# Cross-attention in a decoder layer: value products of two or three key tiles issued together, context copied out one slot earlier

**Trace summary.** The page is one execution under the profiler, slowest core; times in us unless marked ns, Lnnn a source line. Parts: engine busy times, 40 slices in busy tenths (PEclk is TensorE's granted clock), DMA queues, the critical chain, the costliest instruction groups (busy, mean ns, idle before and its releaser), DMA issues. The chain is left out here.

```text
span 1395.3 us, 19615 instructions
## 1 busy us (share of the span) xinstructions
PE 1222.6 (88%) x6456; PEld 704.5 (50%) x6456; DVE 768.3 (55%) x1427; ACT 589.7 (42%) x1017; POOL 683.2 (49%) x601
## 2 busy tenths in 40 slices
PE   3497787884799999999999999999999799999990
PEld 3254545453455545555545555555555356666660
DVE  6576767654444575455774556654557354433325
ACT  3355464663244464444544444543444322222222
POOL 0033332342056777566868577686677921311112
PEclk8597989796799999999999999999999999999995
DMA  5590000001000010000010000000002641211105
GB/s 185 177 318 26 1 1 0 0 26 34 13 0 1 0 37 12 1 1 0 1 48 31 1 1 1 24 32 1 1 0 65 232 139 32 77 44 42 42 27 181
DMA packets 33130, 64.79 MB, mean 46 GB/s; under 512 B 4349, under 2 KB 22526, under 8 KB 32768
## 3 DMA queue, kind: packets, MB, share of 16 engines
q1 hardware_dynamic: 23328, 32.41, 7.3%
q10 hardware_dynamic: 6304, 22.76, 5.1%
q0 software_dynamic: 3408, 8.46, 1.7%
HBM read 53.06 MB, written 28.51 MB: 58 GB/s over the span
## 5 line engine op out<-in xcount | busy, mean ns | idle before, releaser
L662 POOL TENSOR_TENSOR acc<-acc,PX 128x1024 f32<-128x1024 f32 (+1 forms) x176 | 418.7, 2379 | 138.9 <-ACT PX L926 132.2
L926 ACT ACTIVATE PX<-PS 128x1024 f32<-128x1024 f32 (+1 forms) x208 | 212.3, 1025 | 269.6 <-PE PS L1741 263.0
L1392 DVE TENSOR_REDUCE mxp<-PS 128x2 f32<-128x804 f32 x256 | 241.9, 989 | 131.0 <-PE PS L1656 130.8
L1752 PE MATMUL PS<-PX,V 128*64 128x512 f32 (+1 forms) x832 | 222.8, 621 | 2.2 <-ACT PX L926 1.1
L598 POOL TENSOR_SCALAR_AFFINE_SELECT A<-A 128x128 f32<-128x128 f32 x256 | 86.0, 348 | 221.7 <-ACT A L806 219.3
L1810 PE MATMUL PS<-W,XBT 128*128 x312 | 149.5, 603 | 1.1 <-ACT XBT L958 0.8
L806 ACT ACTIVATE A<-PS 128x512 f32<-128x512 f32 (+3 forms) x256 | 99.4, 436 | 97.0 <-PE PS L1550 89.9
L711 POOL DMA_INDIRECT Y<-yb,goal_u x39 | 38.3, 982 | 190.7 <-DVE yb L1458 190.0
L1550 PE MATMUL PS<-qT,kT 128*128 128x512 f32 (+3 forms) x256 | 88.3, 420 | 26.9 <-ACT A L806 21.7
L1741 PEld LDWEIGHTS PS<-QH,KH 64*128 64x128 f32 (+1 forms) x416 | 38.3, 181 | 145.5 <-issue 87.6
L1741 PE MATMUL PS<-QH,KH 64*128 64x512 f32 (+1 forms) x416 | 102.9, 491 | 2.5 <-ACT PX L926 1.3
(11 more groups left out here) (275 smaller groups left out, 2126.9 us busy)
## 6 DMA issues: line engine op xcount, KB each, us to landing
W<-in_w SPq DMA_DIRECT2D x24, 512.0 KB, 5.3
XB<-XG ACTq DMA_DIRECT2D x39, 130.0 KB, 2.1
yl<-Y SPq DMA_DIRECT2D x8, 512.0 KB, 6.8
X<-in_x SPq DMA_DIRECT2D x1, 2048.0 KB, 11.9
out<-X SPq DMA_DIRECT2D x8, 256.0 KB, 2.1
xt_raw<-in_xt SPq DMA_DIRECT2D x3, 512.0 KB, 4.7
c_raw<-in_ctxt SPq DMA_DIRECT2D x6, 200.0 KB, 2.4
c_raw<-in_ctxt SPq DMA_DIRECT2D x12, 100.0 KB, 2.5
```

The source lines that it names most:

```text
L662: ins = pool.tensor_tensor(sums[0:r], sums[0:r], PX[0:r, (NL * p + t) % NP, :, :], ALU.add)
L926: act.activation(PX[0:r, u % NP, :, :], PS[0:r, score_buffer(u):score_buffer(u) + 2, :], ACT.Exp, scale=XD ** -0.5)\
L1392: dve.tensor_reduce(mxp[:, p % 2, :, v % NT, v // NT:v // NT + 1].rearrange("p a o -> p (a o)"), PS[:, k:k + 2, 0:BW], AX, ALU.max)\
L1752: mm = pe.matmul(PS[rows, 4, :], V[0:LROWS[j], j, P * p + XD * half:P * p + XD * half + XD], PX[0:LROWS[j], u % NP, half, :], start=(j == ...
```

**Old kernel.**

| what | value |
|---|---|
| median of 3 runs | 1397.64 us (1395.01 to 1398.87) |
| the profiled execution | 1397.12 us, span 1395.3 us |
| PE busy | 1222.6 us, 88% of the span |
| DVE / ACT / POOL busy | 768.3 / 589.7 / 683.2 us |
| value products, L1752 | 832 records, 222.8 us busy |
| scores, L1741 | 4 groups of 416 records, 350.8 us busy |

**Reference program.**

```python
def _L0_xattn_ref(x, context, Wq, Wk, Wv, Wo, bo):
    q = (x @ Wq).reshape(B, S, HEADS, DIM_HEAD).transpose(0, 2, 1, 3)
    k = (context @ Wk).reshape(B, L, HEADS, DIM_HEAD).transpose(0, 2, 1, 3)
    v = (context @ Wv).reshape(B, L, HEADS, DIM_HEAD).transpose(0, 2, 1, 3)
    attn = jnp.einsum('bhsd,bhld->bhsl', q, k) * scale
    attn = jax.nn.softmax(attn, axis=-1)
    out = jnp.einsum('bhsl,bhld->bhsd', attn, v)
    out = out.transpose(0, 2, 1, 3).reshape(B, S, INNER)
    return out @ Wo + bo
```

**Patch.** Value products leave the slot after their tile. For p of 1 to 3 they are issued in slots 2, 4, 6, 8 and 10 (two tiles each) and 12 (three tiles); none is issued in slots 0, 1, 3, 5, 7, 9 and 11. For p = 0 they mostly stay, with pairs in slots 7, 10 and 12 and none in slots 0, 6 and 9. A pair's last tiles no longer go into the next pair's slot 0, so `ocopy` moves from slot 1 to slot 0. The second `wo` moves from slot 8 to slot 9 where `op` comes from the same batch.

```diff
             steps = []
             if p >= 1 or not first:
                 ob, op = (0, p - 1) if p >= 1 else (-1, PAIRS - 1)
+                if j == 0:
+                    steps += [(ob, ("ocopy", op))]
                 if j == 1:
-                    steps += [(ob, ("ocopy", op)), (ob, ("total", op)), (ob, ("hout", op, 0))]
+                    steps += [(ob, ("total", op)), (ob, ("hout", op, 0))]
...
-                if j in (7, 8):
-                    steps += [(ob, ("wo", op, j - 7))]
+                second = 9 if p >= 1 else 8
+                if j in (7, second):
+                    steps += [(ob, ("wo", op, 0 if j == 7 else 1))]
...
+        VALUES_FIRST = {1: [0], 2: [1], 3: [2], 4: [3], 5: [4], 7: [5, 6], 8: [7], 10: [8, 9], 11: [10], 12: [11, 12]}
+        VALUES_LATER = {2: [0, 1], 4: [2, 3], 6: [4, 5], 8: [6, 7], 10: [8, 9], 12: [10, 11, 12]}
...
-                        if j == 0 and u >= 1:
-                            values_t(b, u - 2)
-                            values_t(b, u - 1)
-                        elif j == 0 and not first:
-                            values_t(b - 1, U - 2)
-                            values_t(b - 1, U - 1)
-                        elif 1 <= j < NL - 1:
-                            values_t(b, u - 1)
+                        for t in (VALUES_LATER if p >= 1 else VALUES_FIRST).get(j, []):
+                            values_t(b, NL * p + t)
...
             cross_attention(B - 1, False, False)
-            values_t(B - 1, U - 2)
-            values_t(B - 1, U - 1)
```

**Estimate beforehand.** TensorE was taken to bound the kernel in the slots. Per pair -0.4 + 0.86 + 0.35 = +0.8 us, in some eleven pairs +9; with p = 0 and the last pair, 1397.6 + 9 + 2.5 - 1 = 1408 us, range 1400 to 1416.

**Effect.** The kernel now needs 1.1% more time.

The changed kernel took 1411.19 us (median of 4 runs, 1408.72 to 1413.09) against 1397.02 us for the kernel before: a ratio of 1.0109 with a 95% interval of 1.0089 to 1.0129, so it is slower by about 14 us. The four runs of each do not overlap (1395.01 to 1398.87 us before). The profiled execution took 1408.72 us, 11.6 us more than that of before.

What follows compares the result with a forecast made beforehand.

Steps and rivals of the forecast that it cites:

- The free product in slot 11: Slot 11, p of 1 to 3: without its value product TensorE idles about 1.0 us; 0.86 us moves to slot 12.
- QL: Slot 0: `total` must wait for QL, 0.35 us a pair; `v` waits some 1.3 us in three batches.
- Fewer switches: Five slots (0, 3, 5, 7, 9) save about 0.15 us each; net gain about 0.4 us per pair after slot 12.
- the new group in slot 12: Slot 12, between two runs of scores: the added group of value products costs some 0.35 us, by estimate.
- the step out of slot 0: Slot 0 without value products: `total` waits for QL, 0.35 us a pair; for p = 0 `v` waits, +2 to +3 us.
- a group less and a group more: Per pair, slot 0 loses a group, saving about 0.15 us; slot 12 gains one, costing some 0.35 us.
- The last pair: The last pair, which has no successor, gains about 1 us.
- The strongest way to the other side: Removed groups save 0.35 us on both sides, MR and QL copies run earlier: near 1391 us; faster by over 0.3%: 0.10.

**Why the prediction was right in its total, and where it missed.**

The forecast was 1408 us, range 1400 to 1416 us, with slower as the likely side; 1411.2 us was measured. The total was right partly by luck: one cost of some 8 us was missing from it, one of some 7.5 us that it did have came to about 1 us, and another price holds only in company.

**Main cause.** TensorE, which bounds the cross-attention (busy for 717.3 of its 740.1 us before), waits 24.0 us longer there (46.8 against 22.8 us idle). Two moves make it. Leaving slot 11 without a value product gave waits of 11.1 us in eleven places for MR, which ScalarE copies out of the `mrow` product and the next pair's first scores read; with that product alone put back the changed kernel took 1399.1 instead of 1411.2 us. Moving the second `wo` product to slot 9 gave 12.1 us of waits for VectorE's addition into X; with that alone put back it took 1403.3 us. With both put back it took 1390.2 us, 6.5 us less than the kernel before.

**The free product in slot 11: right, with a condition.** The forecast said that the scores of the next pair could not start earlier, so that TensorE would idle about 1.0 us in each of some eleven places. It idled up to 1.0 us in eleven. It priced this at 0.86 us a pair, 9.5 us; put back in the changed kernel it was worth 12.1 us, and 13.1 us where the second `wo` product was back too. But moved alone in the kernel before, it made 10.5 us of waits and left the time where it was (1397.2 against 1396.0 us). There the wait for VectorE's `pos` ahead of the `q` product fell from 4.8 to 2.8 us, other waits by 2.3 us, and the falls of the clock, 5.1 us, went, so that the cross-attention grew only by 3.0 us in the profiled execution. Its mean granted clock was 0.932 to 0.937 in all ten runs, against 0.927 to 0.933 before. That the shorter wait on `pos` is what kept the clock up is argued from the rows, as the fall came right behind that wait before; it was not tried by itself.

**QL: right.** QL is the low part of the `q` product, which VectorE writes before it frees the bank for the next product. The forecast had waits for it of 0.35 us a pair ahead of `total` and some 1.3 us in three batches ahead of `v`. The trace has 3.0 us in eleven places (0.27 us each) and 4.2 us in three (1.4 us each).

**Fewer switches: right in kind, somewhat low in size.** Fewer switches between kinds of product were to save 0.4 us in each of eleven pairs, 4.4 us, and small savings besides. TensorE's busy time in the cross-attention fell by 717.3 - 712.8 = 4.5 us while the falls of the clock inside it rose from 5.1 to 6.9 us, so the work itself shrank by some 6 us. The forecast counted five groups that disappear per pair (slots 0, 3, 5, 7 and 9) and left out the one in slot 1; at its own 0.15 us that is 1.7 us more, 6.1 us in all. Its 0.35 us for the new group in slot 12 had no row, but the trace after bears it out: the last score product ahead of the group of three starts at 652.13 us, the second one behind it at 655.52 us. Less two of the 0.23 us steps at which score products follow each other, 2.93 us are left, 0.35 us more than three times 0.86 us. The Trainium skill's page "TensorEngine Tiling (Array Packing)", section "Key Properties", says that a change of the tiling mode drains TensorE. The rows agree that a group has a fixed cost: a value product alone takes 1.01 us and the second of two together 0.86 us. That the drain is this cost is not shown.

**The step that was missing: `wo` in slot 9.** The sum had no term for the move of the second `wo` product from slot 8 to slot 9. Slot 9 already held `xt`, `ft` or `counts` in some pairs, all through the same PSUM bank, and VectorE empties that bank only behind the slot's two maxima (1.89 us) and then needs 0.68 us. The trace shows 12.1 us of waits. Moved alone in the kernel before, it took the time from 1396.6 to 1412.9 us. In the changed kernel the net is about 8 to 9 us (1411.2 - 1403.3, and 1399.1 - 1390.2), as it also removes 4.0 us of waits for the exponents.

**What covered the miss: the step out of slot 0.** A pair's last products went from the next pair's slot 0 into slot 12. The forecast's terms for this are a group less and a group more (+0.2 us a pair), QL ahead of `total` (+0.35 us), `v` (+2.5 us) and the last pair (-1 us), together some 7.5 us. With the two costly moves put back and these products too, the kernel took 1388.7 instead of 1390.2 us: the step cost 1.4 us, if anything. The QL waits came as forecast (7.2 us more), but the forecast hadn't seen that the kernel before waits ahead of `q` for `pos`, which VectorE makes from a routing product in the same bank, 4.8 us in two places, and that its clock falls behind each of them, 5.1 us. The products in slot 12 stand ahead of `q`, and these waits are gone; with the products back in slot 0 waits of 4.0 us on `pos` and falls of 1.7 us were there again. So a missing cost of 8 us and a missing gain of about 6 us nearly cancelled. That was luck. Why the fall of the clock took 1.7 us there and 5.1 us in the kernel before, with waits on `pos` of 4.0 and 4.8 us, is not known. Most of what the change gains lies in the pairing in slots 2 to 10: alone it took 1388.7 us against 1396.0 us for the kernel before, 7.3 us less, where 0.15 us for each of four groups in eleven pairs makes 6.6 us.

**The last pair: wrong, and small.** It was to gain about 1 us. From its first scores to the end of its last value product it took 44.4 us, against 42.8 us before (1086.57 to 1130.99 and 1073.60 to 1116.44). The clock's falls in it took some 1.6 us more than before, so without them it is even and no gain shows.

**The strongest way to the other side** was that MR and QL would be copied earlier because ScalarE and VectorE are less bunched. MR wasn't: from `mrow` to the first scores it took 1.67 us before and after. For QL the trace shows waits near the forecast's, 0.27 and 1.4 us each.

**What to carry to other kernels.**

Before a product is moved out of a slot, look at whether it stands under a wait: the time from the producer to the held instruction (1.67 us here) shows whether its work was free. Such a price is not fixed: here it was 12 to 13 us in the changed kernel and nothing in the kernel before. When two steps share one PSUM bank, count what the emptying engine has queued ahead of the copy; moving one step by one slot cost 16.3 us in the kernel before and about 8 us in the changed one. A change of several moves can be a gain with one move too many: taken apart, this one held a kernel of 1390.2 us, and with a third move put back one of 1388.7 us.

**What the runs showed of the hardware.**

A wait costs more than its length when the clock falls behind it. In the kernel before, the waits of 2.51 and 2.27 us on `pos` were each followed at once by some 3 to 6 us at or near the lower level. In the changed kernel the wait of 2.27 us at 688 us was too (0.50 in every window of 1 us from 688 to 694 us), but a second one of 2.27 us, which ended at 883 us, was not: there the clock fell only at 892 us, behind a further wait of 1.00 us (on MR, ended at 890.4 us). With tile 10's product back in slot 11 and no wait on MR, the same two waits of 2.27 us on X went the other way round: behind the one that ended at 690.3 us the clock stayed at 1.00, behind the one that ended at 880.2 us it fell to 0.50 within 1 us. Nor was any of the waits of about 1.0 us on MR followed by a fall in the trace with that product moved alone. Waits of 1.51 us ahead of one `xt` and three `ft` transposes were followed by windows at full clock, one of 1.50 us ahead of `counts` by windows at 0.91 and 0.75. So the length of the wait alone doesn't settle it, and what does is left open. With the second `wo` product moved alone the falls took 10.2 us, 5.1 us more than in the kernel before, beside 13.0 us of waits on X. Idle time there grew by 11.2 us and busy time by 5.6 us, which makes the 16.8 us by which the cross-attention grew. The granted clock also differs from run to run: the changed kernel with `wo` back ran in 1395.16 us at a mean granted clock of 0.938 and in 1409.13 us at 0.928, with the same instructions, so that a difference of a few us between two single executions of this kernel says little without the clock beside it.
